# GpSimd adds VectorE's four partial sums of a tile to its own, and VectorE reduces four slots instead of eight

**Profiler page.** How to read it: one execution, slowest core, us unless ns; L and a number is a source line. 1 busy time by engine, 2 the same in 40 slices (tenths; PEclk the granted TensorE clock), 3 DMA queues, 4 the chain that set the end, 5 groups by cost and what they waited for, 6 DMA issues and landing times.

```text
span 738.1 us, 10207 instructions
## 1 busy us (share of the span) xinstructions
PE 672.4 (91%) x2612; PEld 482.8 (65%) x2612; DVE 579.4 (78%) x1364; ACT 437.0 (59%) x1524; POOL 486.3 (66%) x406
## 2 busy tenths in 40 slices
PE   0275899999999999999999999999999999999998
PEld 0233576767676767676677867776666666777776
DVE  1243698799999999899997566797999989889810
ACT  3013476757576767767673554676767675768801
POOL 5815668686878777777777356477777778455600
PEclk9988999999999999999999999999999999999989
DMA  6147321323122221313131211211313131300000
GB/s 200 23 115 264 91 83 36 81 50 83 48 75 56 52 79 33 97 18 111 21 97 26 76 43 13 77 49 30 98 19 111 21 96 25 105 19 1 1 1 0
DMA packets 58169, 46.59 MB, mean 63 GB/s; under 512 B 37910, under 2 KB 40560, under 8 KB 57856
## 3 DMA queue, kind: packets, MB, share of 16 engines
q1 hardware_dynamic: 52066, 41.14, 20.1%
q0 software_dynamic: 5632, 1.33, 2.1%
q10 hardware_dynamic: 414, 3.48, 1.3%
HBM read 8.95 MB, written 0.00 MB: 12 GB/s over the span
## 4 chain that ended last, share of the span: by engine, by line
PE 41%; POOL 21%; DMA 11%; SPq 9%; DVE 8%; issue 7%; ACT 3%; DVEq 0%; POOLq 0%; ACTq 0%
POOL rows_in L616 13%; PE ps_y L287 9%; PE ps_y L288 9%; PE ps_y L289 8%; POOL sums L641 8%; PE ps_z L315 5%; PE ps_x L272 4%; SPq L204 3%; PE ps_tail L298 3%; DVE sums L428 3%; DVE x_k L437 2%; DVE prod L449 2%; DMA second<-x_t 2%; DMA x_t<-rows_in 2%; DMA rows_in<-table,idx 2%
## 5 line engine op out<-in xcount | busy, mean ns | idle before, releaser
L641 POOL TENSOR_TENSOR sums<-sums,scaled 128x512 f32<-128x512 f32 x224 | 289.0, 1293 | 167.4 <-ACT scaled L505 153.7
L428 DVE SCALAR_TENSOR_TENSOR sums<-ps_y,x_g,sums 128x128 f32<-128x128 f32 x1152 | 315.1, 339 | 46.8 <-PE ps_y L289 36.9
L287 PE MATMUL ps_y<-k_hi,x_hi 128*128 128x512 f32 x640 | 314.0, 491 | 1.5 <-DVE x_lo L453 1.5
L505 ACT ACTIVATE scaled<-ps_y,x_g 128x128 f32<-128x128 f32 x896 | 251.2, 392 | 87.9 <-PE ps_y L289 85.6
L288 PE MATMUL ps_y<-k_lo,x_hi 128*128 128x512 f32 x640 | 253.4, 396 | 0.0
L289 PE MATMUL ps_y<-k_hi,x_lo 128*128 128x512 f32 x640 | 253.1, 395 | 0.0
L505 ACT ACTIVATE sums<-ps_y,x_g 128x128 f32<-128x128 f32 x512 | 146.8, 373 | 135.0 <-PE ps_y L289 134.4
L616 POOL DMA_INDIRECT rows_in<-table,idx x176 | 196.4, 1116 | 43.0 <-issue 30.0
L449 DVE TENSOR_TENSOR prod<-second,first 120x512 f32<-120x512 f32 x112 | 133.5, 1192 | 52.2 <-DMA first<-x_t 44.2
L287 PEld LDWEIGHTS ps_y<-k_hi,x_hi 128*128 128x128 f32 x640 | 120.8, 189 | 57.8 <-DVE sums L428 16.1
L288 PEld LDWEIGHTS ps_y<-k_lo,x_hi 128*128 128x128 f32 x640 | 120.9, 189 | 47.5 <-issue 21.7
(11 more groups left out here) (52 smaller groups left out, 115.1 us busy)
## 6 DMA issues: line engine op xcount, KB each, us to landing
second<-x_t SPq DMA_DIRECT2D x112, 240.0 KB, 3.5
first<-x_t SPq DMA_DIRECT2D x48, 80.0 KB
rows_in<-table,idx POOLq DMA_INDIRECT x176
gram<-k ACTq DMA_DIRECT2D x1, 2560.0 KB, 12.1
x_t<-x_t SPq DMA_DIRECT2D x32, 80.0 KB
k_sb<-k SPq DMA_DIRECT2D x1, 2560.0 KB
blocks<-x_g SPq DMA_DIRECT2D x128, 10.0 KB
x_t<-rows_in SPq DMA_DIRECT2D x32, 27.5 KB
```

The costliest lines, as they stand in the source:

```text
L287: pe.matmul(y[:], hi, k1_hi[:, ks], start=True, stop=False)
L428: dve.scalar_tensor_tensor(out=acc, in0=y, scalar=s, in1=acc, op0=ALU.mult, op1=ALU.add).then_inc(mac_done, 1)
L505: ins = act.activation(dst[:, i * H:(i + 1) * H], ps_y[q % YR][:, i * H:(i + 1) * H], ACT.Copy, scale=x0_g[:, g % GR * DG + j, n * MB + i: ...
L641: pool.tensor_tensor(dst, dst, scaled[:, add % SR, :], ALU.add).then_inc(pool_added, 1)
```

**Timings so far.**

| what | us |
|---|---|
| time before, median of 3 (738.47 to 741.58) | 741.25 |
| the profiled execution's own time | 740.05 |
| its span in the profile | 738.1 |
| TensorE matmul busy | 672.4 (91%) |
| VectorE busy | 579.4 (78%) |
| GpSimd busy | 486.3 (66%) |
| ScalarE busy | 437.0 (59%) |
| TensorE busy from 60 to 380 us, 320 us | 302.78 |
| TensorE busy from 380 to 700 us, 320 us | 313.69 |
| VectorE busy from 60 to 380 us, 320 us | 287.93 |
| VectorE busy from 380 to 700 us, 320 us | 271.50 |

**Task.**

```python
def _L0_rec_ref(x0, k0, k1, k2):
    B, M, D = (512, 40, 16)
    DIMS = [128, 128, 128]
    x = x0
    outputs = []
    for k in (k0, k1, k2):
        x = jnp.einsum('bhd,bmd,ohm->bod', x, x0, k)
        outputs.append(jnp.sum(x, axis=-1))
    return jnp.concatenate(outputs, axis=1)
...
z = _L0_rec_ref(e, L0_rec_k0, L0_rec_k1, L0_rec_k2)
h = jnp.concatenate([z, dense_ctx], axis=1)
h = jnp.maximum(h @ W_top1 + b_top1, 0.0)
h = jnp.maximum(h @ W_top2 + b_top2, 0.0)
y = h @ W_top3
```

**Modification.** GpSimd adds slots 0 to 3 to slots 4 to 7 once VectorE's last sum and its own last add of the tile are done, and signals `folded`. The reduction waits for that and reads four slots. The reduction stands behind bank 8 of the next tile instead of bank 6, and most gram matmuls three banks later; at the middle of the batch (`GRAM[TURN]`) the second one stays at bank 10.

```diff
-REDUCE_Q = 6
+REDUCE_Q = 8
...
-GRAM = [((0, DG * g - 2), (10, DG * g - 1), (20, DG * g), (30, DG * g + 1)) for g in range(G)]
-GRAM[0] = ((20, 0), (30, 1))
-GRAM[TURN] = ((0, HT - 2), (10, HT - 1))
-GRAM[TURN + 1] = ((1, HT), (4, HT + 1), (7, HT + 2), (12, HT + 3), (20, HT + 4), (30, HT + 5))
+GRAM = [((3, DG * g - 2), (13, DG * g - 1), (23, DG * g), (33, DG * g + 1)) for g in range(G)]
+GRAM[0] = ((23, 0), (33, 1))
+GRAM[TURN] = ((3, HT - 2), (10, HT - 1))
+GRAM[TURN + 1] = ((1, HT), (4, HT + 1), (7, HT + 2), (14, HT + 3), (23, HT + 4), (33, HT + 5))
...
             def reduce_x2(n):
                 g, j = n // DG, n % DG
-                dve.wait_ge(mac_done, (g * NV + V_AT[j + 1]) * MB)
-                dve.wait_ge(pool_added, g * NADD + ADD_AT[j + 1])
+                dve.wait_ge(folded, n + 1)
                 if n >= X2R:
                     dve.wait_ge(gram_full, n - X2R + 1)
-                dve.tensor_reduce(x2_k[:, n % X2R, :], sums[:, n % NJ].rearrange("p s o -> p o s"),
+                dve.tensor_reduce(x2_k[:, n % X2R, :], sums[:, n % NJ, MB:2 * MB, :].rearrange("p s o -> p o s"),
                                   AX.X, ALU.add).then_inc(x2_ready, 1)
...
                 for j in range(DG):
                     dst = sums[:, (g * DG + j) % NJ, MB:2 * MB, :].rearrange("p s o -> p (s o)")
+                    chain = sums[:, (g * DG + j) % NJ, 0:MB, :].rearrange("p s o -> p (s o)")
                     for e in range(2, S_AT[j + 1] - S_AT[j]):
...
+                    pool.wait_ge(pool_added, g * NADD + ADD_AT[j + 1])
+                    pool.wait_ge(mac_done, (g * NV + V_AT[j + 1]) * MB)
+                    pool.tensor_tensor(dst, dst, chain, ALU.add).then_inc(folded, 1)
```

**Forecast.** The prediction took TensorE as the bound; 8 us of the gram's waits saved, less 1.5 us at the middle of the batch and 0.5 us at the end, gave 6 us: 735 us, range 724 to 748.

**Effect.** Slower: a run takes 0.95% more time than it did.

The changed kernel takes 745.92 us (median of 18), the kernel before 739.67 us beside it (median of 18): a ratio of 1.0095, 95% interval 1.0072 to 1.0117, slower by 0.95% (the quotient of the two medians alone is 1.008). The prediction was 735 us with a range of 724 to 748; the measured time is inside the range, but on the other side of no change: a gain was forecast and a loss came.

The account below looks back on a forecast made before the run.

Parts of the forecast that it names:

- The bound: Steady part, 60 to 700 us: TensorE busy 616 of 640 us, so the change can only touch its 24 us idle.
- The step that failed: GpSimd's added work: 64 adds of 1293 ns, 83 us on an engine busy 486 of 738 us.
- the late adds: Where GpSimd gathers: some 2.9 us later, against a gram over 2.1 us later and a reduction 1 us shorter; roughly even.
- The strongest way to the other side: Gathers 1.5 to 2.6 us later per group, TensorE stopped 0.8 us in 14 groups: 748 us; slower had chance 0.25.
- VectorE's gain: The 64 reductions read half the elements, about 0.99 us less each: some 62 us back for VectorE.
- Products slowed by GpSimd's adds: VectorE's products starting beside the new add: 30 at up to 1.3 us more, up to 39 us taken back.
- The gram's wait for the reduced tile: TensorE's gram matmul, 15.9 us in 23 waits before the change: 8 us of it saved.
- At the middle of the batch: The gram stays at bank 10 while its reduction moves from 6 to 8: a loss of 1.5 us.
- At the end: 1.3 us of add replaces 1.0 us of reduction, with one more handover: a loss of 0.5 us.

**Why the prediction was wrong.**

The main cause: the 64 new adds fill GpSimd. In a group that gathers rows, GpSimd had 33.7 us of work in a group of 38.53 us before. After the change it has 39.28 us, in which it waits for no other engine, and 39.28 us is then the distance of the groups. From the transposes of the first group to those of the last it takes 10.0 us more than before, and the changed kernel is slower by 0.95% (745.92 against 739.67 us). Three runs show it. With the later reduction and grams alone the kernel took 734.18 us. The same with GpSimd adding 1.25 us a tile that nobody reads took 743.45 us. And the changed kernel with its new add cut to a quarter of the columns, which leaves three quarters of VectorE's partial sums out of the result, took 731.78 us.

Point by point:

- The bound. The prediction took TensorE as the bound, busy 616 of 640 us, and priced the change by TensorE's idle time. GpSimd had room then; the change made it the engine that sets the groups' distance, and a sum over TensorE's idle time before the change can't show that.
- The step that failed: the prediction put the new adds at "83 us on an engine that is busy 486 of 738 us", as if they fell into free time. The 252 us that this leaves are not where the adds fall. In the groups that gather, the page's busy time leaves out 0.2 to 0.3 us before each gather (43.0 us before all 176), and real waits were only 2.88 + 1.98 = 4.9 us a group; the four adds need 5.3 us (4 x 1.32). The prediction did look at the late adds, found 2.9 us of added lateness in the gathering tiles, and set it against the three banks by which the gram moves. But lateness is made up only if the engine has time left in the rest of the group, and it had none: the backlog passes to the next group, until the group itself gets longer.
- The strongest way to the other side, as the prediction had it, was that the adds delay the gathers, that the first factor of VectorE's products lands later, and that VectorE's lag stops TensorE 0.8 us in each of 14 groups, which it summed to 748 us. The sum doesn't come out: 14 x 0.8 us on 741.25 us is 752 us. That 748 is near 745.92 us is luck. VectorE's wait for the first factor did rise, from 28.1 to 47.7 us, but it isn't what costs: with the new adds narrow it is still 45.6 us, and that kernel took 731.78 us. Why it rose wasn't isolated; with the later places alone it is 35.3 us.
- VectorE's gain was right in size: some 62 us forecast (half of 126.3 is 63), 58.2 us measured (126.3 to 68.1). Products slowed by GpSimd's adds were counted at up to 39 us; they take 7.6 us more in all (141.1 against 133.5). VectorE's busy time fell by 48.8 us, inside the forecast 25 to 60. It bought nothing while GpSimd set the distance of the groups.
- The gram's wait for the reduced tile: 8 of 15.9 us to be saved, 10.1 us were. At the middle of the batch, where the gram stays at bank 10 while its reduction moves, 1.5 us were forecast, and the longest wait is 1.6 us. At the end 0.5 us was forecast; from the last group's transposes to the end the changed kernel takes 1.7 us more (103.7 against 102.1), in one execution of each.
- Not in the prediction: with the gram at bank 3 the transposes of the next group's embeddings, at bank 5, wait for ScalarE's copy of it, 13.4 us in all. It looks like the culprit, as it is more than the loss. It isn't: with the transposes at bank 8 it fell to 1.8 us and the kernel took 748.35 us, the groups 39.30 us as before.
- A gain near the forecast one was there to be had without the fold. The later places alone gave 0.9954 (0.9928 to 0.9979), 4 us, where 6 us were forecast for the whole. It isn't the forecast's sum, though: in that kernel the gram's wait fell by 12.0 us (15.9 to 3.9), and the transposes' wait took 12.5 us back (0.8 to 13.3). Where the 4 us come from wasn't isolated; TensorE's busy time is 3.5 us lower there (668.9 against 672.4). With the fold at the old places the kernel took 762.64 us, as VectorE then waits 86.4 us for the folded tile.

The Trainium skill, in "GPSIMD Engine Reference", section "Engine selection", puts elementwise work on VectorE and calls GpSimd about half as fast for two inputs. The rows here agree: an add of 128x512 took 1.29 us on GpSimd, a product of 120x512 on VectorE 0.69 us where no add was in its way. Half a reduction (0.91 us of VectorE's time a tile) was paid for with an add of 1.32 us.

**What to carry to other kernels.**

An engine's room is read in the part of the loop that is fullest, as its waits for other engines over one period, not as its idle share of the whole span: here 66% busy over the span meant 4.9 us free in a group of 38.53. Before work is moved to an engine, add its new work to its period and compare that with the period as it is: 33.7 + 5.3 us against 38.53 us would have told the sign here. And a new wait on the bounding engine isn't yet a cause: if another engine sets the period, its removal only moves the loss. Taking away the 13.4 us that TensorE waited before the transposes left the groups at 39.3 us.

**What the runs showed of the hardware.**

A product on VectorE that meets adds on GpSimd can take until behind the second of two in a row. In the changed kernel (timelines of VectorE and of GpSimd) the product ends at 275.65 us, 0.55 us after the second add:

```profile
272.63 3.02 DVE L449 TENSOR_TENSOR prod<-second,first 120x512 f32<-120x512 f32 x1
```

The adds are those that start at 272.56 and 273.81 us in GpSimd's timeline (1.29 us each). This is no single case: ten products of the changed kernel took 3.00 to 3.03 us. The longest was 2.41 us in the kernel before, and the shortest 0.67 us in both. The Trainium skill, in "SBUF — State Buffer", section "Who interferes with whom", names a pair of ports that the two engines share as an exclusive lock; the trace agrees in that the product ends 0.55 us behind the second add, about a product's time; whether it stood still until then the trace doesn't show. That the second add, which started 1.18 us after the product, should also come ahead of it I had not expected.
